# Argument products over four row groups and low images in four buffers, in a two-layer convolution and attention kernel

### Which function is being tuned?

```python
# layer 0, on g = _gn(x)
xr = g.reshape(b, c, PH, fh, PW, fw).mean(axis=(3, 5))
q, k, v = split(einsum('bchw,oc->bohw', xr, w_qkv)); q, k = _l2norm(q), _l2norm(k)
attn = softmax(einsum('bhld,bhmd->bhlm', q, k) * temperature)
out = einsum('bhlm,bhmd->bhld', attn, v)
out = image.resize(out, (b, TD, h, w), 'bilinear')
out = einsum('bchw,oc->bohw', out, w_proj)
out = (out - mean) * rsqrt(var + EPS_BN) * bn_gamma + bn_beta   # mean, var over b, h, w
x = x + out
# layer 1, on gx = _gn(x) in groups of 32 channels
xh_g, xw_g = split(w1 @ concat(gx.mean(axis=3), gx.mean(axis=2)) + b1)
gated = gx * sigmoid(xh_g) * sigmoid(xw_g)
x1 = (gated - mu) / sqrt(var + EPS) * gn_gamma + gn_beta
x2 = w_pw @ (depthwise3x3(gx, w_dw) + b_dw) + b_pw
fm = abs(rfft2(gx, norm='ortho')).mean(axis=-1)
freq_feat = bilinear_resize(fm) * w_fp.sum(axis=1) + b_fp
s1, s2 = softmax(x1.mean((-2, -1))), softmax(x2.mean((-2, -1)))
weights = sum_c(s1 * x2) + sum_c(s2 * x1) + freq_feat
x = x + gx * sigmoid(weights)
```

### What does the change do?

- `arguments` is called twice per tile instead of four times; each call does four products over four row groups (32 rows each), where before it did two products over two row groups. The quarters of the output come in another order. The first call now stands behind `row_sums`, and waits for the last spectrum copy `b3`; the second waits for `sig1`.
- ScalarE copies spectra 2 and 3 back to back, ahead of front passes 2 and 3. VectorE copies the row sums before the last `gate_columns`. The softmax weight is formed right behind it. The multiply calls come in the new order.
- SyncE issues the first map store ahead of the load of x for tile i+2.
- In the middle stage the reduction `osum` is done in six parts, four of them in the last image period; the weights are loaded earlier; the sums product uses the unscaled projection and is scaled after; the low images use four buffers, `mid` is cast by ScalarE instead of VectorE, and the column tiles are done one behind each image. The loops of this stage over images are unrolled.

```diff
-ARG_ROWS = [0, 3, 1, 2]
+ARG_ROWS = [0, 1, 3, 2]
...
+        ylow = [carve(CH) for _ in range(4)]
+        part = [[carve(CH, BF16) for _ in range(3)] for _ in range(4)]
...
# SyncE
-            sp.wait_ge(vector_image_end.sem, vector_image_end.at(B - 1, "cov"))
-            sp.wait_ge(tensor_image_end.sem, tensor_image_end.at(B - 1, "cov"))
-            sp.wait_ge(tensor_head.sem, tensor_head.at(B * PAIRS - 1, "out"))
-            sp.wait_ge(scalar_head.sem, scalar_head.at(B * PAIRS - 1, "exp"))
+            sp.wait_ge(scalar_squares.sem, scalar_squares.at(B * TPB - 1, "sq"))
+            sp.wait_ge(pool_fold.sem, pool_fold.at(B * TPB - 1, "fours"))
...
                     load_low(i + 2, u)
+                map_out(i, 0)
+                if load:
                     load_x(i + 2)
-                map_out(i, 0)
                 map_in(i, 0)
...
# GpSimd
-            def low(b):
-                for k in range(2):
-                    n = 2 * b + k
-                    pool.wait_ge(vector_low.sem, vector_low.at(n, "mid"))
-                    pool.tensor_tensor(part[k][2], ylow[k], part[k][1], op=ALU.subtract).then_inc(pool_low.done("lo"), 1)
-
-            low(0)
-            with pool.Fori(1, B) as b:
-                low(b)
-
-
-            pool.wait_ge(lows[0], 16 * (6 * B))
-            pool.wait_ge(lows[1], 16 * (6 * B))
+            for n in range(2 * B):
+                pool.wait_ge(scalar_mid.sem, scalar_mid.at(n, "mid"))
+                pool.tensor_tensor(part[n % 4][2], ylow[n % 4], part[n % 4][1], op=ALU.subtract).then_inc(pool_low.done("lo"), 1)
...
# ScalarE
+            def low_hi(n):
+                act.wait_ge(vector_add.sem, vector_add.at(n, "c1"))
+                if begun(n - 4):
+                    act.wait_ge(lows[n % 4], 16 * (6 * (n // 4)))
+                act.activation(part[n % 4][0], ylow[n % 4], ACT.Copy).then_inc(scalar_low.done("hi"), 1)
+
+            def low_mid(n):
+                act.wait_ge(vector_low.sem, vector_low.at(n, "rest"))
+                act.activation(part[n % 4][1], ylow[n % 4], ACT.Copy).then_inc(scalar_mid.done("mid"), 1)
...
-            low(0)
-            with act.Fori(1, B) as b:
-                low(b)
+            for n in range(2 * B):
+                low_hi(n)
+                if begun(n - 1):
+                    low_mid(n - 1)
+                if n % 2 == 1 and begun(n - 3):
+                    low_columns(n // 2 - 1)
+            low_columns(2 * TPB - 1)
+            low_mid(2 * B - 1)
...
                 back = begun(i - 1)
-                for k in range(4):
-                    rows_done(i, k)
-                    if k == 0:
-                        gate_softmax(i)
-                    if new:
-                        front(i + 1, 1 - u, k)
+                rows_done(i, 0)
+                gate_softmax(i)
+                if new:
+                    front(i + 1, 1 - u, 0)
+                rows_done(i, 1)
+                if new:
+                    front(i + 1, 1 - u, 1)
+                rows_done(i, 2)
+                rows_done(i, 3)
+                if new:
+                    front(i + 1, 1 - u, 2)
+                    front(i + 1, 1 - u, 3)
                 gate_rows(i, u)
...
# VectorE
+            def osum_part(k):
+                o, (b0, b1) = k % 2, ((0, 7), (7, 14), (14, 16))[k // 2]
+                dve.tensor_reduce(osum[:, o, b0 * PW:b1 * PW].rearrange("p (b w) -> p b w", w=PW),
+                                  oall[:, o, b0:b1, :].rearrange("p b (h w) -> p b w h", h=PH),
+                                  axis=AX.X, op=ALU.add).then_inc(vector_bn.done(f"osum{k}"), 1)
...
             dve.wait_ge(vector_bn.sem, vector_bn.at(0, "scale"))
+            dve.wait_ge(tensor_sums.sem, tensor_sums.at(0, "z"))
+            for o in range(2):
+                dve.tensor_tensor(wp[:, o, :], wp[:, o, :], bgam, op=ALU.mult).then_inc(vector_bn.done(f"wscale{o}"), 1)
+            dve.tensor_copy(ob[0], oall[:, :, 0, :]).then_inc(vector_ob.done("ob"), 1)
...
+            def column_rows():
+                for k in range(4):
+                    s, c = divmod(k, 2)
+                    d = slice(c * 512, c * 512 + 512)
+                    dve.tensor_tensor(zc[s][:, d], bank[4 + k][:, :], bgam[:, d], op=ALU.mult).then_inc(vector_bn.done(f"zs{k}"), 1)
+                dve.wait_ge(vector_bn.sem, vector_bn.at(0, "zs3"))
+                for s in range(2):
+                    dve.scalar_tensor_tensor(zc[s], bbet, 1.0 * PH, zc[s], op0=ALU.mult,
+                                             op1=ALU.add).then_inc(vector_bn.done(f"zc{s}"), 1)
...
+            def low_rest(n):
                 dve.wait_ge(scalar_low.sem, scalar_low.at(n, "hi"))
-                dve.tensor_tensor(ylow[k], ylow[k], part[k][0], op=ALU.subtract).then_inc(vector_low.done("rest"), 1)
-                dve.wait_ge(vector_low.sem, vector_low.at(n, "rest"))
-                dve.tensor_copy(part[k][1], ylow[k]).then_inc(vector_low.done("mid"), 1)
-
-            def low(b, u, more=True):
-                if more:
+                dve.scalar_tensor_tensor(ylow[n % 4], ylow[n % 4], 1.0, part[n % 4][0], op0=ALU.mult,
+                                         op1=ALU.subtract).then_inc(vector_low.done("rest"), 1)
+
+            for b in range(B):
+                if b + 1 < B:
                     if begun(b - 1):
                         dve.wait_ge(tensor_low.sem, tensor_low.at(2 * b - 1, "y"))
-                    nxt = oall[:, :, b + 1, :] if isinstance(b, int) else oall[:, :, bass.ds(b + 1, 1), :].squeeze(2)
-                    dve.tensor_copy(ob[1 - u], nxt).then_inc(vector_ob.done("ob"), 1)
-                low_add(2 * b, 0)
-                if begun(b - 1):
-                    low_split(2 * b - 1, 1)
-                low_add(2 * b + 1, 1)
-                low_split(2 * b, 0)
-
-            low(0, 0)
-            low(1, 1)
-            with dve.Fori(1, B // 2 - 1) as pr:
-                low(2 * pr, 0)
-                low(2 * pr + 1, 1)
-            low(B - 2, 0)
-            low(B - 1, 1, more=False)
-            low_split(2 * B - 1, 1)
-
-
-            dve.wait_ge(lows[0], 16 * (6 * B))
-            dve.wait_ge(lows[1], 16 * (6 * B))
-            dve.wait_ge(vector_low.sem, vector_low.at(2 * B - 1, "mid"))
+                    dve.tensor_copy(ob[1 - b % 2], oall[:, :, b + 1, :]).then_inc(vector_ob.done("ob"), 1)
+                if b == 0:
+                    column_rows()
+                for n in (2 * b, 2 * b + 1):
+                    low_add(n)
+                    if begun(n - 1):
+                        low_rest(n - 1)
+            low_rest(2 * B - 1)
...
+            def softmax_weight(i):
+                dve.wait_ge(scalar_gate.sem, scalar_gate.at(i, "expcol"))
+                dve.reciprocal(SM[:, 13:14], SM[:, 11:12]).then_inc(vector_gate.done("rsum"), 1)
+                dve.wait_ge(vector_gate.sem, vector_gate.at(i, "rsum"))
+                dve.tensor_tensor(SM[:, 14:15], SM[:, 12:13], SM[:, 13:14], op=ALU.mult).then_inc(vector_gate.done("s2"), 1)
+                dve.wait_ge(vector_gate.sem, vector_gate.at(i, "s2"))
+                dve.tensor_tensor(SM[:, 15:16], colw[:, GAMMA:GAMMA + 1], SM[:, 14:15], op=ALU.mult).then_inc(vector_gate.done("sg"), 1)
...
             def weights(i):
-                dve.wait_ge(scalar_gate.sem, scalar_gate.at(i, "expcol"))
-                dve.reciprocal(SM[:, 13:14], SM[:, 11:12]).then_inc(vector_gate.done("rsum"), 1)
-                dve.wait_ge(vector_gate.sem, vector_gate.at(i, "rsum"))
                 dve.wait_ge(pool_gate.sem, pool_gate.at(i, "rstd"))
-                dve.tensor_tensor(SM[:, 14:15], SM[:, 12:13], SM[:, 13:14], op=ALU.mult).then_inc(vector_gate.done("s2"), 1)
-                dve.tensor_tensor(SM[:, 15:16], colw[:, GAMMA:GAMMA + 1], SM[:, 6:7], op=ALU.mult).then_inc(vector_gate.done("sg"), 1)
-                dve.wait_ge(vector_gate.sem, vector_gate.at(i, "sg"))
-                dve.tensor_tensor(SM[:, 16:17], SM[:, 14:15], SM[:, 15:16], op=ALU.mult).then_inc(vector_gate.done("alpha"), 1)
...
+                    if q == 3:
+                        row_sums(i)
                     gate_columns(i, u, q)
-                row_sums(i)
+                softmax_weight(i)
                 gate_rows(i, u)
                 if back:
                     multiply(i - 1, 1 - u, 0)
-                    multiply(i - 1, 1 - u, 1)
+                    multiply(i - 1, 1 - u, 2)
                 if new:
...
                 gate_variance(i)
                 if back:
-                    multiply(i - 1, 1 - u, 2)
+                    multiply(i - 1, 1 - u, 1)
                 weights(i)
                 weight_map(i)
...
# TensorE
-            pe.wait_ge(vector_bn.sem, vector_bn.at(0, "wscale1"))
             for s in range(2):
                 for c in range(2):
+                    if s + c == 0:
+                        pe.wait_ge(vector_bn.sem, vector_bn.at(0, "mean1"))
+                    if s == 1:
```

(125 more changed lines are left out.)

73 lines of the change are left out of this document (37 added, 36 removed).

### Where does the old version spend its time?

The page is one execution under the profiler, slowest core; times in us unless marked ns, Lnnn a source line. Parts: engine busy times, 40 slices in busy tenths (PEclk is TensorE's granted clock), DMA queues, the critical chain, the costliest instruction groups (busy, mean ns, idle before and its releaser), DMA issues.

```text
span 6581.2 us, 141466 instructions
## 1 busy us (share of the span) xinstructions
PE 5850.6 (89%) x46582; PEld 4742.3 (72%) x46582; DVE 5393.3 (82%) x10321; ACT 5073.5 (77%) x7335; POOL 1270.8 (19%) x554
## 2 busy tenths in 40 slices
PE   1888887679999999999999999999999999999998
PEld 1666664267777777777777777777777777777776
DVE  3677774668888888888888888888888888888887
ACT  4788861168888888888888888888888888888887
POOL 7999970300000000000000000000000000000000
PEclk8888887989999999999999999999999999999998
DMA  7888851423333333333333333333333333333332
GB/s 286 297 300 298 298 209 42 163 93 124 125 122 120 121 120 121 125 126 122 122 120 120 120 120 120 120 120 122 125 126 121 120 121 120 120 123 125 125 122 101
DMA packets 529058, 945.37 MB, mean 144 GB/s; under 512 B 380944, under 2 KB 414832, under 8 KB 496240
## 3 DMA queue, kind: packets, MB, share of 16 engines
q1 hardware_dynamic: 495616, 936.28, 40.5%
q10 hardware_dynamic: 33280, 8.39, 0.5%
q0 software_dynamic: 112, 0.05, 0.0%
HBM read 622.70 MB, written 321.91 MB: 144 GB/s over the span
## 4 chain that ended last, share of the span: by engine, by line
issue 81%; POOL 13%; PE 2%; DVE 1%; DMA 1%; ACT 1%; POOLq 0%; SPq 0%; DVEq 0%; ACTq 0%
POOL arena L517 8%; POOL arena L553 2%; POOL arena L557 2%; POOL arena L521 1%; POOL arena L534 1%; DMA arena<-in_x 1%; PE pair L1504 0%; PE pair L1691 0%; PE pair L1494 0%; PE pair L1555 0%; PE pair L1665 0%; PE pair L1586 0%; PE pair L1682 0%; PE pair L1865 0%; ACT arena L587 0%
## 5 line engine op out<-in xcount | busy, mean ns | idle before, releaser
L1748 PE MATMUL pair<-turn,arena 128*128 128x164 f32 x8192 | 1230.7, 306 | 99.4 <-DVE arena L1235 63.7
L1748 PEld LDWEIGHTS pair<-turn,arena 128*128 128x128 f32 x8192 | 1149.8, 190 | 231.5 <-issue 172.6
L1789 PE MATMUL pair<-dft_row,arena 128*128 128x128 f32 x8192 | 1036.4, 280 | 0.9 <-ACT arena L752 0.6
L553 POOL TENSOR_TENSOR arena<-arena 128x1 f32<-128x1 f32 x128 | 123.3, 963 | 4442.5 <-DVE arena L1212 4442.5
L1789 PEld LDWEIGHTS pair<-dft_row,arena 128*128 128x128 f32 x8192 | 956.1, 192 | 23.2 <-ACT arena L772 17.1
L1819 PE MATMUL pair<-arena,dft_col 64*128 64x256 f32 (+1 forms) x8192 | 946.2, 381 | 0.0
L1195 DVE SCALAR_TENSOR_TENSOR arena<-arena,pair 128x1024 f32<-128x1024 f32 x512 | 622.2, 1215 | 271.2 <-PE pair L1721 259.6
L1819 PEld LDWEIGHTS pair<-arena,dft_col 64*128 64x128 f32 x8192 | 778.1, 189 | 80.8
L772 ACT ACTIVATE arena<-pair 128x1024 f32<-128x1024 f32 x512 | 519.8, 1015 | 221.2 <-PE pair L1789 221.2
L1299 DVE TENSOR_TENSOR arena<-arena 128x1024 f32<-128x1024 f32 x512 | 673.8, 1316 | 17.0 <-DVE arena L1293 0.2
L1385 DVE SCALAR_TENSOR_TENSOR arena<-arena 128x1024 f32<-128x1024 f32 x512 | 645.6, 1281 | 29.8 <-ACT arena L825 11.7
(11 more groups left out here) (234 smaller groups left out, 9997.0 us busy)
## 6 DMA issues: line engine op xcount, KB each, us to landing
arena<-in_x SPq DMA_DIRECT2D x256, 2048.0 KB, 7.7
out<-arena SPq DMA_DIRECT2D x512, 512.0 KB, 4.0
arena<-low SPq DMA_DIRECT2D x768, 68.0 KB, 2.6
low<-arena SPq DMA_DIRECT2D x96, 256.0 KB, 2.0
map_turn<-arena SPq DMA_DIRECT2D x256, 64.0 KB, 2.3
arena<-map_turn SPq DMA_DIRECT2D x1024, 16.0 KB
col_sums<-arena ACTq DMA_DIRECT2D x32, 256.0 KB, 4.0
arena<-col_sums SPq DMA_DIRECT2D x128, 64.0 KB, 3.8
```

What stands on the lines that cost most here:

```text
L1748: ins = mm(at_, X[u][:, (c0 + c) * P:(c0 + c + 1) * P], turn[:, :], start=True, stop=True)
L1789: ins = mm(bank[2 + 2 * (k % 2) + c // 4][:, (c % 4) * P:(c % 4 + 1) * P], data, dft_row[:, :], start=True, stop=True)
```

### How fast was the old version?

| | before |
|---|---|
| median of 3 runs, us | 6587.49 |
| profiled execution, us | 6582.97 (span 6581.2) |
| busy share, PE / DVE / ACT / POOL | 89% / 82% / 77% / 19% |
| 3400 to 3800 us (400 us): PE / DVE / ACT busy, us | 375.54 / 352.76 / 330.08 |
| same, PEclk | 1.00 |
| 1200 to 1240 us (40 us): PE / DVE / ACT / POOL busy, us | 28.06 / 25.35 / 8.44 / 14.57 |
| mean granted TensorE clock | 0.967 of full speed |

### What did the forecast say?

TensorE was taken to set the pace over 128 tile periods, busy 376 of 400 us. From 6587 us, 109 us for the tiles and 63 us for the middle stage came off: 6415 us, range 6320 to 6500.

### What happened to the run time?

Change in run time: +0.99%.

| | before | after |
|---|---|---|
| median, us | 6587.03 (4 runs, 6582.51 to 6587.97) | 6652.13 (4 runs, 6641.34 to 6658.80) |
| ratio after / before | | 1.0099, 95% interval 1.0081 to 1.0116 |
| profiled execution: span, us | 6581.2 | 6657.0 |
| mean granted TensorE clock | 0.967 | 0.951 |
| first enlargement product of the tile stage starts at, us | 1329.40 | 1243.12 |

The account below looks back on a forecast made before the run.

Parts of the forecast that it names:

- Argument products over four row groups: Tile stage: eight instructions of a new call take about 1.3 us, the two calls 2.6 us instead of 4.25.
- the rival, that four groups do not overlap: Tile stage: no overlap beyond two row groups, arguments still 4.25 us, 0.9 us a tile lost, 6640 us; slower: 0.04.
- The tile stage was to be shorter by 109 us: Third stage, 128 tiles: about 0.55 us from the chain plus 0.3 from softmax and map store, 0.85 us a tile.
- The idle time of 0.28 us of TensorE for ScalarE behind the weight map: Tile stage: this existing wait caps what is left of the 1.65 us argument saving, to about 0.55 us.
- the wait for the last spectrum copy ahead of the row sums: Tile stage: row sums come first; the copy should be done 0.75 us sooner, but TensorE idles before it.
- The middle stage was to be shorter by 63 us: Runs once: about 12 us of reductions, 8.6 of sums products, 15.7 of column tiles, 28 of low images, small corrections.
- The saving in the low images: Middle stage: four buffers, column tiles inside, 163 us for 32 halves shrinks to about 135, so 28 us.

### Why was the prediction wrong?

**The main cause.** The forecast was 6415 us, 172 us faster; the kernel took 6652 us, 65 us slower. Unrolling the middle stage moved VectorE's loop over the tiles from instruction 787 to 847 of its program, to a place from which VectorE fetches its loop anew in every pass: 239 transfers of 8 KB between 2000 and 6000 us, none before. With nothing changed but 30 idle instructions in front of the loop, the transfers stop and the kernel takes 6423 us. So the fetches cost 229 us, and hide a gain of 166 us over the kernel before. With 128 such instructions, one block of 8 KB, the transfers and the 6651 us come back.

**The step that failed.** The sum counted engine work, waits on other engines and transfers of data, each read from the rows. It had no term for instructions, since the trace of before had no such transfer in the loop. The diff showed the reason to ask: it turned loops of the middle stage into straight code in front of a loop of 271 instructions, which fills a little over two blocks of 128. All terms were right in sign. The failed step is the tacit one that the tile loop, apart from its edits, runs as it did; the refetching of instructions, put at nothing, measured 229 us.

**How the fetches become 229 us.** In each pass of two tiles VectorE stood still at the row maximum (128.4 us in 48 passes, 2.7 us each) and at the first addition of the low image (112.7 us in 47 passes, 2.4 us each). The addition had some 2.2 us of slack, the wait for TensorE that is there without fetches too (213.5 us in 99 times, in the changed kernel with its loop moved by 30 instructions). What is left over reached TensorE, which waited for the addition:

```profile
PE pair L1745 <- DVE arena L1211: 126.6, 70, 3.3
```

(the kernel after, waits from 2000 to 6000 us: sum, times, longest). Behind such an idle time the granted clock often fell from 2.4 to 1.2 GHz: TensorE had 46 idle times of over 1.5 us, and within 3 us behind 25 of them the lower level began. Over 2000 to 6000 us the kernel after did less work at a granted clock of 0.98, the kernel with the loop moved more at 0.99; the windows of the two kernels, that of after first:

```profile
2000.00:6000.00 4000.00, 3565.06 (x31506) 3037.48 (x31504) 3412.92 (x6967) 3174.72 (x4672) 244.11 (x192) 0.98 0.35 118
```

```profile
2000.00:6000.00 4000.00, 3673.75 (x32926) 3132.72 (x32925) 3560.65 (x7289) 3310.04 (x4883) 254.17 (x200) 0.99 0.36 123
```

The first pair of brackets counts TensorE's products: 31506 against 32926, 4.5% more in the same 4000 us. The trace's record of the granted clock has 51 stretches, most of 3.4 us, at the lower level in the kernel after, 25 with the loop moved (which has no idle time of TensorE over 1.5 us), and 2 in the kernel before: the new order of work has some of its own. By an estimate from the two rows of windows, for the same 31506 products the kernel with the loop moved needs 173 us less: 123 us less idle time of TensorE, and 50 us less busy time, which is the clock's part.

**Two parts of the change make the fetch dear.** The kernel before, moved so that it fetches just as often (247 transfers), took 6583 us: its one idle time of 1.5 us fits within the slack. The changed kernel differs in two things, and each was tried alone. With the x load again ahead of the map store, VectorE's program untouched, the changed kernel took 6560 us, 92 less; the idle time at the row maximum fell from 2.7 to 1.5 us. The reverse edit in the moved kernel of before added 55 us (6638 us) and made 1.5 us into 2.8 us. Without fetches the order is worth nothing (6422 against 6423 us). What the order of the two does to the fetch is open. It does not move the load of 2 MB: the load is issued 7.4 us ahead of the loop's jump back with the store first, and 7.3 us with the load first. What moves is the traffic of the map. With the store first, the map's reads, 64 KB in packets of 256 bytes, run from 1 us ahead of the jump to 2 us behind it, and otherwise from 2 to 5 us behind it. The mean time of an instruction packet is 0.56 us in the first case and 0.39 us in the second; that the map's small packets delay those of the instructions is a guess, which no run tried. The second thing is the place of the loop, to a few instructions. The changed kernel moved by 125 instead of 128 instructions loses the idle time ahead of the addition and takes 6531 us against 6651; the kernel before moved by 64 instead of 60 gains one of 0.8 us and takes 6639 us against 6583. The savings of 92 and 121 us were measured each by itself and may overlap; no run made both edits, so it is not shown that they make up the 229 us. In both, idle time of TensorE is the smaller part. For the same 31506 products between 2000 and 6000 us, the load first saves by the same estimate 33 us of idle and 39 us of busy time (24 stretches at the lower clock), and the place three instructions earlier 26 and 62 us (10 stretches).

**Why this place.** The second idle time shows where a block ends. In the compiled program of the changed kernel the first addition is instruction 853, and it is the one that stands still. Moved by three instructions less than a block, the operation behind the addition (856 - 3 = 853) stands still instead. In the kernel of before moved by 64, it is instruction 860, which would be an edge seven instructions later; why it is later there is not known. With edges every 128 instructions from these places on, each loop that fetched begins 6 to 13 instructions ahead of an edge and touches four blocks (the changed one as it is, and moved by 125 and 128 instructions; that of before moved by 60 and 64), and each that did not touches three (the changed one moved by 30; that of before as it is). The numbers fit four blocks of 8 KB on the engine, one of them the next block in advance: a loop of three blocks stays there, one of four needs five, which is the number of transfers in each pass. The number of blocks itself was not measured. The Trainium skill, page "Runtime: NRT & Kernel Launch", section "Instruction fetch mechanics", says that a taken branch whose target is outside of the current window forces a fetch before execution can go on, and the trace agrees (2.54 us of issue time at the first work of the loop, behind a jump back at 3699.48 us, with the loop's first instruction at 3703.37). The same section has the store refilled in blocks of 16 KiB; here the transfers of that queue are 8 KB each and a shift of 8 KB restores the slow state, so the measurement decides for 8 KB.

**The terms of the forecast, read where no fetch hides them** (the changed kernel with its loop moved by 30 instructions, span 6421.5 us against 6581.2 before).

- Argument products over four row groups: expected 1.3 us a call, measured 1.14 us for eight instructions of about 0.6 us; four over two groups took 1.13 us before. Right, and the rival, that four groups do not overlap, is refuted by the same row.
- The tile stage was to be shorter by 109 us (0.85 us a tile). From its first enlargement product to the end it took 5179 us (from 1242.1) against 5252 us: 72 us. The idle time of 0.28 us of TensorE for ScalarE behind the weight map was read rightly as the cap, and two costs were undercounted: the wait for the last spectrum copy ahead of the row sums is 0.75 us (0.4 us before), and the second column transform now waits 0.65 us for a sigmoid. The granted clock has 25 stretches at the lower level between 2000 and 6000 us, against 2 before. The first two rows are waits with the loop moved, 2000 to 6000 us, the third is the one of before:

```profile
PE pair L1797 <- ACT arena L778: 74.9, 100, 0.8
PE pair L1847 <- ACT arena L831: 64.6, 100, 0.6
```

```profile
PE pair L1769 <- ACT arena L772: 36.2, 95, 0.4
```

- The middle stage was to be shorter by 63 us; the tile stage began 87 us sooner. The saving in the low images was undersized: expected to shrink from 163 to 135 us, they took 124 us (first to last product, 1098.7 to 1222.9), with TensorE busy all the time.

Together 160 us by the spans, 166 by the medians, against 172 expected: the sum was near, through two errors of opposite sign, 37 us too much and 24 us too little.

### What carries over to other kernels?

Code in front of a loop is not free of consequences: where its length changes, look at the instruction queue within the loop and at idle time put down to "issue" at the loop's first work, before anything in the new order is blamed. A few idle instructions ahead of the loop (here 30, worth 229 us) tell the two apart, and heal it. By the reading above, the loop at risk is one that touches one block more when it begins near a block's end. An idle time measured to the operation that it delays says nothing about what came earlier: take a mark that does not move with it, as the loop's jump back. A periodic stall costs only what is longer than the slack behind it, so the same number of fetches was free in one version (6583 us) and cost 229 us in the next.

### What did the runs show of the hardware?

- VectorE fetched 8 KB at a time, five blocks in each pass of a loop of 271 instructions (17 KB), or none at all, by the loop's place alone (239 transfers between 2000 and 6000 us at two places 128 instructions apart, none at one 30 instructions on).
- Three or four instructions of 64 bytes changed the time of a kernel by 121 us (6651 to 6531 us) and 56 us (6583 to 6639 us).
- The order of a store of 64 KB and a load of 2 MB changed the idle time behind the loop's jump back from 1.5 to 2.7 us, while the load kept its place.
- Four row groups overlap as well as two: eight instructions of 32x128 by 512 over four groups took 1.14 us, four over two groups 1.13 us.
